# Two attention layers of a conditioned sequence block: normalized x turned by block loads and VectorE

## The chip, the cores and the metric

One Trainium2 chip, one of its cores. The metric is the device time of one execution in microseconds (us), median of three runs. The kernel is written by hand: each engine has its own instruction list, and semaphores order them.

## The reference, cut to what matters

Thirty-two sequences of 256 positions with 256 features go through two residual layers. The first is softmax attention over 16 heads of 16, the second attention with softmaxes over features and positions; behind each stand a normalization scaled and shifted by a condition, a silu and a product.

```python
x = _L0_cond_ref(x, cond, mask_f, ...)      # (32, 256, 256)
x = _L1_cond_ref(x, cond, mask_i, ...)

# _L0_cond_ref
xn = layer_norm(x, norm_w, norm_b)
q = (xn @ q_w + q_b).reshape(Bx, Tx, H, -1)
k = (xn @ k_w + k_b).reshape(Bx, Tx, H, -1)
att = jnp.einsum('bnhl,bmhl->bnmh', q, k)
att = att + (1.0 - mask) * -1000000.0
att = jax.nn.softmax(att, axis=2)
v = ((xn @ v_w + v_b) * src_mask[:, :, None]).reshape(Bx, Tx, H, -1)
y = jnp.einsum('bnmh,bmhl->bnhl', att, v).reshape(Bx, Tx, Dx)
h = layer_norm(y, sb_norm_w, sb_norm_b) * (1.0 + scale) + shift
return x + jax.nn.silu(h) @ out_w + out_b
```

## The kernel before, in words

The first layer runs in 32 turns, `for t in range(B)` on each engine, one sequence entering per turn and each sequence passing through several turns; the second layer follows, with its own turns (`second`). All products that need it are made of high and low parts (`product`, L1512), so most tiles exist twice.

In turn t of the first layer, sequence t is normalized x, turned, and multiplied to q, k and v. VectorE makes its mean and variance (`stats`), GpSimd normalizes (`xnorm`, L432, written as `xn`), TensorE turns it with four transposes into the PSUM bank `psX` (`xturn`, L1668), ScalarE copies the high part out (`xturned`, L677), and VectorE subtracts it for the low part (`xlow`, L1100). TensorE's `qk` (L1680) and `vals` (L1691) then multiply, and their results go through the same bank `psX`. GpSimd splits q and k into parts (`split`, L469: one operation for the high part, one for the low), and SyncE lays the parts out by heads with DMAs (`parts`, L304).

The scores of a sequence are made twice: first with its queries as rows, for the maxima (`rowmax`, units R0 to R7 of a turn; VectorE's `reduce`, L1093, one for each unit, eight in a turn), later with its keys as rows, for the softmax (`scores`, units S0 to S7; ScalarE takes the exponentials). R and S units share three pairs of PSUM banks in the order of the list `UNITS`, so each unit waits until the one three places before it has been read (`freed_pair`, L1572). The order on TensorE is R0 R1 S0, xturn, S1 R2 S2, q product, S3 R3 R4 S4 R5 S5 R6, k product, R7 S6 S7, value product, last y transposes, with the products of probabilities and values between. S5 comes three places behind R4.

VectorE's order in a turn is reductions 0 and 1, `xlow`, 2, statistics, 3, one piece `for_later` (L1084: first the film coefficients, from turn 14 on the second layer's weights), 4, statistics, 5, 6, division, 7, division. The reductions of a turn t belong to the sequences t-2 and t-1 (a lag of 13 units), so the one at place 4, the fifth, is the last of sequence t-2. GpSimd's `csplit` (L477) of that sequence waits for it, and stands in GpSimd's order before `vmask`, `xnorm(t + 1)`, the two splits and `xbias`:

```python
            for t in range(B):
                ynorm(t - 5); csplit(t - 2); vmask(t - 1); xnorm(t + 1)
                split(t, 0); split(t, 1); xbias(t + 1)
```

(the tests for the first and last turns are left out here). SyncE issues every DMA of the kernel, in one order. In a turn: the store of biased x (`xstore`), the load of x, the store of normalized y (`ystore`), then the zero fill and the three q DMAs (`parts(t, 0)`), the column maxima (`c_in`), two masks and the three k DMAs (`parts(t, 1)`).

In the second layer a turned operand is made in another way: y is stored to DRAM normalized and in strips, loaded back by four block loads (`yload`, 64 KB each) and turned by one block transpose on VectorE (`yt_`, L1139).

Of the kernel before, what the change touches and what calls it, by code (L numbers as in the profile page):

```python
# [14 lines left out]
B = 32  # L15
# [27 lines left out]
BIASED = 4  # L43
# [42 lines left out]
def bass_cond_seq_kernel(nc, x, cond, mask_f, mask_i, weights, emb, cols, rows, ident_d, diag_d, fill, out):  # L86
# [3 lines left out]
    fd = nc.dram_tensor("y_second", (B, 128, 2 * D), F32, kind="Internal").ap()  # L90
    yd = nc.dram_tensor("y_normed", (B, 128, 2 * D), F32, kind="Internal").ap()

    with ExitStack() as ctx:
# [85 lines left out]
        xo = sb("xo", [128, 2, D])  # L179
# [39 lines left out]
        s_w0, s_w1 = sem("s_w0"), sem("s_w1")  # L219
        s_lw = [sem(f"s_lw{i}") for i in range(3)]  # L220
# [43 lines left out]
        def _(sp):  # L264
# [123 lines left out]
            for t in range(TURNS):  # L388
                if BIASED <= t < B:
                    xstore(t)  # L390
                if ok(t + 2):
                    sp.wait_ge(s_xn, t + 1)
                    xload(t + 2)
                if ok(t - 5):
                    ystore(t - 5)
                if t < RING:
# [5 lines left out]
                if ok(t):  # L402
                    parts(t, 1)
                if t + 1 < RING:
# [22 lines left out]
        def _(g):  # L427
# [4 lines left out]
            def xnorm(n):  # L432
# [11 lines left out]
                if n >= 1:  # L444
                    g.wait_ge(s_xtr, n)
                for k in range(2):
                    ins = g.tensor_scalar(xn[:, k, :], xt[n % 2][:, k, :], nm[:, k:k + 1], rs[:, k:k + 1],
                                          ALU.add, ALU.mult)
                ins.then_inc(s_xn, 1)

# [59 lines left out]
            def xbias(n):  # L510
                if n == BIASED:
                    g.wait_ge(s_ld[3], 16 * LOADS[3])
                else:
# [4 lines left out]
            def hl0_(n):  # L518
# [3 lines left out]
                g.tensor_tensor(hl[0][n % 2].bitcast(F32R), hb[0][n % 2], hh[0][n % 2], ALU.subtract).then_inc(e_hlp, 1)  # L522

# [71 lines left out]
            for t in range(B):  # L595
                if ok(t - 5):
# [59 lines left out]
        def _(a):  # L656
# [20 lines left out]
            def xturned(n):  # L677
                a.wait_ge(s_xtr, n + 1)
                if n >= 1:
                    a.wait_ge(s_vm, n)  # L680
                a.activation(xT[:, :, :].bitcast(F32R), psX[:, :].rearrange("p (k t) -> p k t", k=2),  # L681
                             ACT.Identity).then_inc(s_xT, 1)
# [47 lines left out]
            def xn_(n):  # L730
# [3 lines left out]
                else:  # L734
                    a.wait_ge(s_xtr, B)
# [125 lines left out]

            for t in range(B):
# [1267 lines left out]
```

## Time and profile before

| | |
|---|---|
| median of 3 runs | 878.36 us (878.15 to 881.82) |
| the profiled execution | 877.89 us |
| its span, first to last instruction | 876.1 us |
| busy: TensorE, VectorE, ScalarE, GpSimd | 96%, 89%, 77%, 73% |
| granted TensorE clock | 1.00 of full speed |

The profile is of one execution. Its span is the time from the first to the last instruction of the program; the execution's own time holds 1.8 us around it. PE is TensorE, DVE is VectorE, ACT is ScalarE, POOL is GpSimd and SPq is the queue of SyncE. L1098 is line 1098 of the kernel. Busy shares are averages over two layers with different limits; the first layer fills about the first 500 us. Rows of a timeline tell start, length, engine, line, what is written from what, and how many instructions were merged; in brackets stands the idle time ahead and what ended it.

### The profile page before, as it was taken

Reading aid. Unit: us, or ns where it says so; the run is one execution under the profiler, and the core shown is the slowest. Engines: PE = TensorE matmul, PEld = TensorE weight load, DVE = VectorE, ACT = ScalarE, POOL = GpSimd, SP = SyncE. Lnnn points to the kernel's source line nnn. Section 1 sums busy time; section 2 is a strip of 40 time slices with the busy share of each in tenths; the row PEclk is TensorE's granted clock in tenths of the full one; section 3 lists DMA queues with packets and bytes.
Section 4 is the critical chain, followed back from the end, with each engine's and each line's share of the span. In section 5 each row is a group of like instructions: output and inputs, shape, how many; then the busy total and the mean of one; then the engine's idle time right before and its main releaser. Section 6 shows DMA issues by size and latency. Waiting matters only on the chain.

```text
span 876.1 us, 23654 instructions
## 1 busy us (share of the span) xinstructions
PE 844.8 (96%) x8196; PEld 693.4 (79%) x8196; DVE 780.8 (89%) x1608; ACT 676.8 (77%) x1200; POOL 642.6 (73%) x1123
## 2 busy tenths in 40 slices
PE   5899999999999999999999988999999999999996
PEld 5677777777777777777877557899999999999996
DVE  5789999999999999999999866899999999999976
ACT  2257777767777777777777795899999999999975
POOL 3457677676767677676767247888988898988875
PEclk9999999999999999999999999999999999999999
DMA  8863544545353544545353414244444444445311
GB/s 262 265 201 127 191 150 162 178 152 175 142 195 132 188 152 158 180 152 177 137 191 141 137 54 119 79 149 141 135 138 133 145 134 136 139 134 154 110 32 61
DMA packets 111127, 130.06 MB, mean 148 GB/s; under 512 B 11232, under 2 KB 70592, under 8 KB 110880
## 3 DMA queue, kind: packets, MB, share of 16 engines
q1 hardware_dynamic: 111008, 128.55, 44.6%
q8 instruction: 66, 1.08, 0.5%
q14 instruction: 53, 0.43, 0.2%
HBM read 42.68 MB, written 31.29 MB: 84 GB/s over the span
## 4 chain that ended last, share of the span: by engine, by line
PE 87%; DVE 5%; issue 3%; POOL 2%; ACT 1%; DMA 1%; SPq 0%; DVEq 0%; ACTq 0%; POOLq 0%
PE psX L1518 16%; PE psY L1639 13%; PE psT L1518 10%; PE psM L1518 9%; PE psT L1618 6%; PE psT L1597 5%; PE psY L1518 5%; PE psT L1799 4%; PE psY L1664 3%; PE psM L1618 3%; PE psY L1752 3%; PE psT L1529 3%; PE psM L1597 3%; PE psX L1676 2%; PE psX L1529 1%
## 5 line engine op out<-in xcount | busy, mean ns | idle before, releaser
L1098 DVE TENSOR_REDUCE sb_cm<-psT 128x4 f32<-128x1024 f32 x168 | 202.4, 1215 | 12.6 <-PE psT L1618 12.4
L670 ACT ACTIVATE sb_P<-psT 128x1024 f32<-128x1024 f32 x176 | 177.7, 1025 | 28.2 <-PE psT L1597 13.8
L1639 PE MATMUL psY<-sb_P,sb_Vp 128*17 128x256 f32 x2048 | 129.4, 381 | 1.8 <-DVE sb_yr L1124 1.2
L1098 DVE TENSOR_REDUCE sb_cm<-psM 128x4 f32<-128x1024 f32 x88 | 107.0, 1215 | 7.5 <-PE psM L1618 7.5
L1518 PE MATMUL psX<-sb_xT,sb_W0h 128*128 128x256 f32 x488 | 93.7, 294 | 1.0 <-ACT sb_qp L689 0.9
L670 ACT ACTIVATE sb_P<-psM 128x1024 f32<-128x1024 f32 x80 | 82.0, 1024 | 12.9 <-PE psM L1597 6.8
L1639 PEld LDWEIGHTS psY<-sb_P,sb_Vp 128*17 128x17 f32 x2048 | 50.2, 97 | 47.7 <-issue 4.7
L474 POOL TENSOR_TENSOR sb_qp<-sb_qp 128x512 fp32r<-128x512 f32 x64 | 82.1, 1282 | 5.3
L1618 PE MATMUL psT<-sb_Ks,sb_Qs 64*128 64x256 f32 x672 | 74.6, 304 | 2.4 <-DVE sb_cm L1098 2.2
L1518 PEld LDWEIGHTS psX<-sb_xT,sb_W0h 128*128 128x128 f32 x488 | 71.4, 192 | 5.6 <-ACT sb_qp L689 1.4
L1597 PE MATMUL psT<-sb_Qs,sb_Ks 64*128 64x256 f32 x704 | 73.9, 294 | 1.6 <-ACT sb_P L670 1.4
L456 POOL TENSOR_SCALAR sb_ve<-sb_mv 128x2 f32<-128x2 f32 x32 | 7.3, 229 | 91.0 <-DVE sb_mv L1132 90.8
L1618 PEld LDWEIGHTS psT<-sb_Ks,sb_Qs 64*128 64x128 f32 x672 | 50.2, 185 | 26.7 <-issue 12.2
L681 ACT ACTIVATE sb_xT<-psX 128x512 fp32r<-128x512 f32 x32 | 19.1, 597 | 61.4 <-PE psX L1676 61.4
L1597 PEld LDWEIGHTS psT<-sb_Qs,sb_Ks 64*128 64x128 f32 x704 | 52.6, 185 | 17.0 <-DVE sb_cm L1098 9.5
L531 POOL TENSOR_TENSOR sb_rs<-sb_ve,sb_ph 128x2 f32<-128x2 f32 x63 | 58.0, 921 | 5.2
L689 ACT ACTIVATE sb_qp<-psX,sb_bq 128x256 f32<-128x256 f32 x122 | 51.1, 472 | 13.6 <-PE psX L1518 9.8
L1518 PE MATMUL psX<-sb_xT,sb_W0l 128*128 128x256 f32 x244 | 48.9, 282 | 0.0
L1799 PE MATMUL psT<-sb_BD,sb_v 128*128 128x136 f32 x256 | 37.9, 291 | 3.9 <-DVE sb_BD L1217 2.9
L464 POOL TENSOR_SCALAR sb_Yn<-sb_yr,sb_nm,sb_rs 128x256 f32<-128x256 f32 x64 | 39.1, 618 | 3.3
L1664 PE MATMUL psY<-sb_ident,sb_yT 128*128 128x128 f32 x256 | 38.8, 274 | 2.7 <-DVE sb_yr L1124 1.4
L471 POOL TENSOR_SCALAR sb_qp<-sb_qp 128x512 fp32r<-128x512 f32 x64 | 40.0, 625 | 1.8 <-ACT sb_qp L689 1.8
(210 smaller groups left out, 2554.3 us busy)
## 6 DMA issues: line engine op xcount, KB each, us to landing
sb_Qs<-sb_qp SPq DMA_DIRECT2D x96, 256.0 KB
sb_Ks<-sb_qp SPq DMA_DIRECT2D x96, 256.0 KB
sb_xt<-in_x SPq DMA_DIRECT2D x32, 256.0 KB, 3.1
y_normed<-sb_Yn SPq DMA_DIRECT2D x32, 256.0 KB, 2.0
sb_u<-y_normed SPq DMA_DIRECT2D x128, 64.0 KB, 2.5
out<-sb_v SPq DMA_DIRECT2D x31, 256.0 KB, 2.4
x_biased<-sb_xo SPq DMA_DIRECT2D x28, 256.0 KB, 2.8
sb_u<-x_biased SPq DMA_DIRECT2D x28, 256.0 KB, 3.1
```

The source lines that it names most:

```text
L471: g.tensor_scalar(qp[w][:, 0, :, :].bitcast(F32R), qp[w][:, 1, :, :], 1.0, 0.0, ALU.mult, ALU.add)\
L474: g.tensor_tensor(qp[w][:, 1, :, :].bitcast(F32R), qp[w][:, 1, :, :], qp[w][:, 0, :, :], ALU.subtract)\
L531: g.tensor_tensor(rs[:, k], ve[:, k], ph[:, :], ALU.pow).then_inc(e_rs[l], 1)
L670: a.activation(P[G % 4][:, :], pairs[place["S", n, g][0]][:, :], ACT.Exp).then_inc(s_ex, 1)
L689: ins = a.activation(qp[w][:, 1, o, :], home("qk"[w], n)[:, T * o:T * o + T], ACT.Identity, bias=bq[:, 2 * w + o:2 * w + o + 1])
L1098: v.tensor_reduce(cm[n % 2][:, 4 * j:4 * j + 4], scores, AX.X, ALU.max, negate=True).then_inc(s_mx, 1)
L1518: ins = pe.matmul(dst, part(lhs[a], d, o), part(rhs[b], d, r), start=(m == 0), stop=(m == 5))
L1597: ins = pe.matmul(pair[:, c:c + 256], Ks[n % RING][p:p + 64, g, 128 * m:128 * m + 128].bitcast(F32R), Qs[n % RING][p:p + 64, g, :].bitcast ...
L1618: ins = pe.matmul(pair[:, c:c + 256], Qs[n % RING][p:p + 64, j, 128 * k:128 * k + 128].bitcast(F32R), Ks[n % RING][p:p + 64, j, :].bitcast ...
L1639: ins = pe.matmul(psY[32 * j:32 * j + 17, y0:y0 + T], Vp[n % RING][:, m, 4 * gr + j, :], Pj[:, c0:c0 + 256], start=(m == 0), stop=(m == 1))
L1664: ins = pe.transpose(psY[:, 128 * q:128 * q + 128], yT[n % 2][:, q, 128 * k:128 * k + 128], ident[:, :])
L1799: ins = pe.matmul(R[i][:, 256 * f:256 * f + 136], qe[n % 2][:, f, 128 * i:128 * i + 128], BD[:, 2 * (n % 2) + f, :], start=True, stop=True)
```

## The change

From sequence 6 (`BY_BLOCK`) on, normalized x is not turned by TensorE. GpSimd's `xnorm`, now a sequence further ahead (`xnorm(t + 2)`), writes it in strips to `xs`; SyncE stores it to DRAM (`nstore`) ahead of the q and k DMAs and loads it back in four blocks (`nblocks`) behind them, into the one tile `xB`; VectorE turns it with one block transpose (`xturn`) between reductions 3 and 4 of the turn before its use, into the one tile `xF`. ScalarE makes the high part from `xF`, and GpSimd the low part (`xlow`, first in its turn). TensorE's last y transposes of a turn come ahead of the value product, and VectorE's division with them. The weights of the second layer are scaled and rounded in steps by GpSimd and ScalarE, as pieces of turns 10 to 27 and 11 to 23, and no more by VectorE. Statistics and x loads run a sequence further ahead. `xo` is the tile `xn`; biased x goes through DRAM from sequence 8 on, not 4, and the bias of sequences 0 to 7 is added in the second layer.

```diff
-BIASED = 4
+BY_BLOCK = 6
+BIASED = 8
...
+            def nstore(n):
+                sp.wait_ge(s_xn, n + 1)
+                sp.dma_start(xnd[n], xs[:, :, :, :, :].rearrange("p a i k c -> p (a i k c)")).then_inc(s_nd, 16)
+
+            def nblocks(n):
+
+                sp.wait_ge(s_nd, 16 * (n - BY_BLOCK + 1))
+                if n > BY_BLOCK:
+                    sp.wait_ge(s_xf, n - BY_BLOCK)
+                by_block = xnd[n].rearrange("(b s) (a e) -> a s b e", s=32, a=4)
+                tile = xB[:, :, :].rearrange("p k t -> p (k t)").rearrange("p (b e) -> p b e", b=4)
+                for q in range(4):
+                    sp.dma_start(tile[32 * q:32 * q + 32, :, :], by_block[q]).then_inc(s_nb, 16)
...
             for t in range(TURNS):
-                if BIASED <= t < B:
-                    xstore(t)
-                if ok(t + 2):
+                if BIASED <= t + 1 < B:
+                    xstore(t + 1)
+                if ok(t + 2) and t < BY_BLOCK - 1:
                     sp.wait_ge(s_xn, t + 1)
                     xload(t + 2)
+                if ok(t + 3) and t >= BY_BLOCK - 1:
+                    sp.wait_ge(s_xn, t + 2)
+                    xload(t + 3)
                 if ok(t - 5):
                     ystore(t - 5)
+                if t + 2 == BY_BLOCK:
+                    sp.wait_ge(s_xn, t + 2)
+                    xload(t + 3)
+                if ok(t + 2) and t + 2 > BY_BLOCK:
+                    nstore(t + 2)
...
                 if ok(t):
                     parts(t, 1)
+                if t + 2 == BY_BLOCK:
+                    nstore(t + 2)
+                if ok(t + 2) and t + 2 >= BY_BLOCK:
+                    nblocks(t + 2)
...
+                if n > BY_BLOCK:
+                    g.wait_ge(s_nd, 16 * (n - BY_BLOCK))
+                elif 1 <= n < BY_BLOCK:
                     g.wait_ge(s_xtr, n)
                 for k in range(2):
...
+                        ins = g.tensor_scalar(xs[:, :, :, k, :].rearrange("p a i c -> p i a c"),
+                                              xt[n % 2][:, k, :].rearrange("p (i a c) -> p i a c", i=2, a=4),
+                                              nm[:, k:k + 1], rs[:, k:k + 1], ALU.add, ALU.mult)
                 ins.then_inc(s_xn, 1)
+
+            def xlow(n):
+                g.wait_ge(s_xT, n + 1)
+                g.wait_ge(s_vm, n)
+                g.tensor_tensor(xT2[:, :, :].bitcast(F32R), xF[:, :, :], xT[:, :, :], ALU.subtract).then_inc(s_xl, 1)
...
+            def for_later(t):
+                i, part = divmod(t - 10, 2)
+                if 0 <= i < 6 and part == 0:
...
+                    g.tensor_scalar(w, w, col[:, 1, i % 2:i % 2 + 1], 1.0, ALU.mult, ALU.mult).then_inc(s_ws, 1)
+                if 1 <= i < 7 and part:
...
+                    g.tensor_tensor(W1l[:, i // 2, i % 2, :].bitcast(F32R), W[1][i // 2][:, i % 2, :],
+                                    W1h[:, i // 2, i % 2, :], ALU.subtract).then_inc(s_w1, 1)
+                elif 24 <= t < 28:
...
             def second(t):
                 if ok(t - 1):
                     rs_(t - 1, 0, e_xn)
+                if t < BIASED:
+                    xb_(t)
...
             for t in range(B):
+                if t >= BY_BLOCK:
+                    xlow(t)
+                if BIASED <= t + 1 < B:
+                    xbias(t + 1)
+                for_later(t)
                 if ok(t - 5):
                     ynorm(t - 5)
                 if ok(t - 2):
                     csplit(t - 2)
                 if ok(t - 1):
                     vmask(t - 1)
-                if ok(t + 1):
+                if t + 1 < BY_BLOCK:
                     xnorm(t + 1)
+                elif ok(t + 2):
+                    xnorm(t + 2)
                 if ok(t):
                     split(t, 0)
                     split(t, 1)
-                if BIASED <= t + 1 < B:
-                    xbias(t + 1)
+                if t + 2 == BY_BLOCK:
+                    xnorm(t + 2)
...
             def xturned(n):
-                a.wait_ge(s_xtr, n + 1)
+                if n < BY_BLOCK:
+                    a.wait_ge(s_xtr, n + 1)
+                    src = psX[:, :].rearrange("p (k t) -> p k t", k=2)
+                else:
+                    a.wait_ge(s_xf, n - BY_BLOCK + 1)
+                    src = xF[:, :, :]
                 if n >= 1:
                     a.wait_ge(s_vm, n)
...
+            def xturn(n):
+
+                v.wait_ge(s_nb, 64 * (n - BY_BLOCK + 1))
+                if n > BY_BLOCK:
+                    v.wait_ge(s_xl, n)
+                v.transpose(xF[:, :, :].rearrange("p i t -> p (i t)").rearrange("p (q b s) -> p b q s", q=4, b=4),
+                            xB[:, :, :].rearrange("p k t -> p (k t)").rearrange("p (b q c) -> p b q c", b=4, q=4))\
+                    .then_inc(s_xf, 1)
...
                 maxima(t, 3)
-                if t >= 4:
-                    for_later(t - 4)
+                if t >= BY_BLOCK and ok(t + 1):
+                    xturn(t + 1)
+                if 4 <= t < 14:
+                    film(t - 4)
                 maxima(t, 4)
-                if t >= 1 and ok(t + 1):
+                if 1 <= t < BY_BLOCK - 1:
                     stats(t + 1, 1)
+                elif t >= BY_BLOCK - 1 and ok(t + 2):
+                    stats(t + 2, 1)
...
+                if t >= BY_BLOCK:
+                    divide(t - 4, 1)
+                if t + 1 == BY_BLOCK:
+                    xturn(t + 1)
                 if ok(t):
                     vbias(t)
-                if ok(t - 4):
+                if ok(t - 4) and t < BY_BLOCK:
                     divide(t - 4, 1)
...
             def qk(n, w):
                 if w == 0:
                     pe.wait_ge(s_xl, n + 1)
+                    if n >= BY_BLOCK:
+                        pe.wait_ge(s_vb, n)
...
                 scores(t, 0)
-                if ok(t):
+                if t < BY_BLOCK:
                     xturn(t)
...
-                if ok(t):
-                    vals(t)
-                if ok(t - 4):
+                if t >= BY_BLOCK:
+                    yturn(t - 4, 1)
+                vals(t)
+                if 4 <= t < BY_BLOCK:
                     yturn(t - 4, 1)
```

## Rows read from the trace of the kernel before

**Rows 1.** The page: busy us (share of the span) and instructions of each engine.

```profile
PE 844.8 (96%) x8196; PEld 693.4 (79%) x8196; DVE 780.8 (89%) x1608; ACT 676.8 (77%) x1200; POOL 642.6 (73%) x1123
```

**Rows 2.** Timeline of POOL, the split of the maxima in turns 5 and 30.

```profile
82.50 0.22 POOL L483 TENSOR_SCALAR sb_cx<-sb_cm 128x32 fp32r<-128x32 f32 x1 [0.32 <-DVE sb_cm L1098]
...
461.96 0.22 POOL L483 TENSOR_SCALAR sb_cx<-sb_cm 128x32 fp32r<-128x32 f32 x1 [0.25 <-DVE sb_cm L1098]
```

**Rows 3.** Timeline of PE, one turn; bare numbers are start and length in us.

```profile
386.17 0.43 PE L1597 MATMUL psT<-sb_Qs,sb_Ks 64*128 64x256 f32 x4
...
392.75 0.66 PE L1676 MATMUL psX<-sb_ident,sb_xn 128*128 128x128 f32 x4
393.33 1.92 PE L1639 MATMUL psY<-sb_P,sb_Vp 128*17 128x256 f32 x32
...
396.09 0.50 PE L1518 MATMUL psX<-sb_xT,sb_W0h 128*128 128x256 f32 x2
```

**Rows 4.** Timeline of DVE, the same turn and the next one.

```profile
384.83 1.21 DVE L1098 TENSOR_REDUCE sb_cm<-psT 128x4 f32<-128x1024 f32 x1
...
398.49 1.23 DVE L1098 TENSOR_REDUCE sb_cm<-psT 128x4 f32<-128x1024 f32 x1 [0.22 <-PE psT L1618]
399.63 0.42 DVE L1078 CAST sb_Woh<-sb_Wo 128x512 fp32r<-128x512 f32 x1
399.96 1.22 DVE L1098 TENSOR_REDUCE sb_cm<-psT 128x4 f32<-128x1024 f32 x1
```

**Rows 5.** Timeline of the queue of SP, the turn before.

```profile
375.64 1.19 SPq L317 DMA_DIRECT2D sb_Qs<-sb_qp  x2
377.01 0.53 SPq L319 DMA_DIRECT2D sb_Qs<-sb_qp  x1
...
381.24 0.60 SPq L340 DMA_DIRECT2D x_biased<-sb_xo  x1
381.88 0.45 SPq L266 DMA_DIRECT2D sb_xt<-in_x  x1
385.91 0.32 SPq L327 DMA_DIRECT2D y_normed<-sb_Yn  x1
386.27 0.59 SPq L314 DMA_DIRECT2D sb_Qs<-sb_zero  x1
```

**Rows 6.** Groups of DVE by line; then its timeline in turn 7.

```profile
L1139 DVE STREAM_TRANSPOSE sb_yF<-sb_u 128x512 f32<-128x512 f32 x32 | 22.4, 701 | 0.0
...
111.25 0.23 DVE L1052 TENSOR_SCALAR sb_FA<-sb_sc,sb_col 128x32 f32<-128x32 f32 x1
111.39 0.25 DVE L1054 SCALAR_TENSOR_TENSOR sb_FB<-sb_sc,sb_col,sb_ev 128x32 f32<-128x32 f32 x1
111.55 1.22 DVE L1098 TENSOR_REDUCE sb_cm<-psT 128x4 f32<-128x1024 f32 x1
```

**Rows 7.** Groups by line: xcount | busy us, mean ns | idle before, releaser.

```profile
L474 POOL TENSOR_TENSOR sb_qp<-sb_qp 128x512 fp32r<-128x512 f32 x64 | 82.1, 1282 | 5.3
...
L464 POOL TENSOR_SCALAR sb_Yn<-sb_yr,sb_nm,sb_rs 128x256 f32<-128x256 f32 x64 | 39.1, 618 | 3.3
...
L447 POOL TENSOR_SCALAR sb_xn<-sb_xt,sb_nm,sb_rs 128x256 f32<-128x256 f32 x62 | 34.1, 556 | 3.4
...
L681 ACT ACTIVATE sb_xT<-psX 128x512 fp32r<-128x512 f32 x32 | 19.1, 597 | 61.4 <-PE psX L1676 61.4
```

**Rows 8.** Timeline of POOL, the same turn.

```profile
383.16 0.23 POOL L456 TENSOR_SCALAR sb_ve<-sb_mv 128x2 f32<-128x2 f32 x1 [2.98 <-DVE sb_mv L1132]
...
386.13 0.22 POOL L483 TENSOR_SCALAR sb_cx<-sb_cm 128x32 fp32r<-128x32 f32 x1 [0.25 <-DVE sb_cm L1098]
...
389.11 1.09 POOL L447 TENSOR_SCALAR sb_xn<-sb_xt,sb_nm,sb_rs 128x256 f32<-128x256 f32 x2
...
392.85 1.27 POOL L474 TENSOR_TENSOR sb_qp<-sb_qp 128x512 fp32r<-128x512 f32 x1
```

**Rows 9.** Queue of SP in the second layer; landing of line 349.

```profile
641.38 1.83 SPq L349 DMA_DIRECT2D sb_u<-y_normed  x4
...
DMA to landing us min/median/max: 2.0/2.5/4.3
```

More of the change, by code:

```diff
@@ L178, in bass_cond_seq_kernel @@
         yF = [sb(f"yF{i}", [128, 2, T]) for i in range(2)]
-        xo = sb("xo", [128, 2, D])
+        xo = xn
+        xs = sb("xs", [128, 4, 2, 2, 32])
+        xB, xF = (sb(n, [128, 2, T]) for n in ("xB", "xF"))
         W = [[w[:, n, :, :] for n in range(3)] + [Wo[l][:, :, :]] for l, w in enumerate((W0, W1))]
@@ L219, in bass_cond_seq_kernel @@
         s_w0, s_w1 = sem("s_w0"), sem("s_w1")
+        s_ws, s_wh, s_woh = sem("s_ws"), sem("s_wh"), sem("s_woh")
+        s_nd, s_nb, s_xf = sem("s_nd"), sem("s_nb"), sem("s_xf")
         s_lw = [sem(f"s_lw{i}") for i in range(3)]
@@ L512, in xbias @@
                     g.wait_ge(s_ld[3], 16 * LOADS[3])
+                    g.wait_ge(s_xtr, BY_BLOCK)
                 else:
@@ L677, in xturned @@
             def xturned(n):
-                a.wait_ge(s_xtr, n + 1)
+                if n < BY_BLOCK:
+                    a.wait_ge(s_xtr, n + 1)
+                    src = psX[:, :].rearrange("p (k t) -> p k t", k=2)
+                else:
+                    a.wait_ge(s_xf, n - BY_BLOCK + 1)
+                    src = xF[:, :, :]
                 if n >= 1:
                     a.wait_ge(s_vm, n)
-                a.activation(xT[:, :, :].bitcast(F32R), psX[:, :].rearrange("p (k t) -> p k t", k=2),
-                             ACT.Identity).then_inc(s_xT, 1)
+                a.activation(xT[:, :, :].bitcast(F32R), src, ACT.Identity).then_inc(s_xT, 1)
             def qk(n, w):
@@ L734, in xn_ @@
                 else:
-                    a.wait_ge(s_xtr, B)
+                    a.wait_ge(s_xtr, BY_BLOCK)
+                    a.wait_ge(s_xs, 16 * (B - BIASED))
                 for i in range(2):
@@ L860, in gathered, with for_later @@
                 ins.then_inc(p_act, 1)
+            def for_later(t):
+                i, part = divmod(t - 11, 2)
+                if 0 <= i < 6 and part == 0:
+                    a.wait_ge(s_ws, i + 1)
+                    a.activation(W1h[:, i // 2, i % 2, :].bitcast(F32R), W[1][i // 2][:, i % 2, :], ACT.Identity)\
+                        .then_inc(s_wh, 1)
+                elif t in (12, 14):
+                    l = t // 2 - 6
+                    a.activation(Woh[l][:, :, :].bitcast(F32R), Wo[l][:, :, :], ACT.Identity).then_inc(s_woh, 1)
             for t in range(B):
@@ L864, in _ @@
                     xturned(t)
+                for_later(t)
                 if t == 0:
@@ L1375, in _ @@
                 maxima(t, 1)
-                if ok(t) and t not in RAMP:
+                if t < BY_BLOCK and t not in RAMP:
                     xlow(t)
@@ L1387, in _ @@
                 maxima(t, 3)
-                if t >= 4:
-                    for_later(t - 4)
+                if t >= BY_BLOCK and ok(t + 1):
+                    xturn(t + 1)
+                if 4 <= t < 14:
+                    film(t - 4)
                 maxima(t, 4)
-                if t >= 1 and ok(t + 1):
+                if 1 <= t < BY_BLOCK - 1:
                     stats(t + 1, 1)
+                elif t >= BY_BLOCK - 1 and ok(t + 2):
+                    stats(t + 2, 1)
                 maxima(t, 5)
@@ L1718, in k_ @@
                     pe.wait_ge(s_yd, 8 * (B - 1) + 6)
-                    pe.wait_ge(s_w1, 12)
+                    pe.wait_ge(s_w1, 6)
                 pe.wait_ge(e_xl, n + 1)
```

42 lines of the change are left out of this document (16 added, 26 removed).

## The prediction, made before the changed kernel ran

> **What bounds the kernel now.** First the page's busy line [rows 1]: TensorE is busy for 96% of the span, VectorE for 89%. Such a share says which engine to doubt, not what a turn waits for, so the next thing is the length of a turn. GpSimd's split of the column maxima runs once a turn: in turn 5 it starts at 82.50 and in turn 30 at 461.96 [rows 2], so 25 turns take 379.46 us, 15.18 each. Then the timeline of one turn on each engine. On TensorE [rows 3] the four transposes of x take 0.58 us of the turn (392.75 to 393.33). The score unit S5 starts at 386.17; it writes the PSUM pair that the fifth reduction of the turn on VectorE reads until 386.04 [rows 4]. So two things nearly coincide: TensorE without a gap, and a loop through PSUM: the fifth reduction ends, S5 may start, TensorE goes once round to the fourth row maximum, VectorE reduces that (from 398.49), does the odd piece of work that stands there, and does the fifth again. By rows this loop is 12.45 + 1.14 + 0.33 + 1.22 = 15.14 us [rows 4]. Last the queue of SyncE [rows 5], which issues every DMA one after another: the six for q and k of one sequence, with three small ones among them, go from 375.64 to 381.24, some 0.6 us for each. Today nothing waits for the end of that queue.
>
> **What the change does, part by part.** From the sixth sequence on, TensorE's four transposes go: 0.58 us a turn less, 14.60 if nothing else held the turn. In VectorE's turn the subtraction that made the low part of x goes to GpSimd, the pieces of the second layer's weights (0.33 [rows 4]) go to GpSimd and ScalarE, and a block transpose of 128x512 comes between the fourth and the fifth reduction. The one that stands in the second layer takes 0.70 [rows 6]; an operation here starts 0.09 before the one ahead ends (399.63 against 398.49 + 1.23 [rows 4]), so 0.61. The PSUM loop becomes 12.45 - 0.58 + 1.14 + 0.61 + 1.21 = 14.83. In turns 6 to 13 the film pieces stay behind the transpose, 0.30 more (111.25 to 111.55 [rows 6]).
>
> On GpSimd the low part of x costs 1.28 (the same shape [rows 7]) and one weight piece a turn about half that, against idle time of 2.98 a turn [rows 8]; the price fits, but the order matters, as the subtraction follows the last split of the turn before. From the end of the fifth reduction to the end of that split are 8.08 us (386.04 to 394.12 [rows 4, 8]); with 0.12 for normalized x written in strips (two at 618 against 556 ns [rows 7]) and 1.28 it is 9.48, then TensorE's q product to the fourth reduction, 2.40 (396.09 to 398.49 [rows 3, 4]), then 1.14 + 0.61 + 1.21: 14.84.
>
> At nothing I cost ScalarE's eight roundings of weights: about 0.6 each, hidden in the 61.4 / 32 = 1.9 us a turn that it waited for the transposes [rows 7], 4.8 us if that cover were gone. Also the x loads and stores that come earlier in SyncE's queue: it stands idle from 382.33 to 385.91 [rows 5]; two issues more ahead of the rest would cost 1.2 a turn without it. The new order of TensorE's last y transposes and the value product costs no work; where VectorE's division is late, TensorE waits in time that the loops leave it. Sequences 4 to 7 now take x straight from the input, and GpSimd adds their bias in the second layer, four operations of 1.28 [rows 7]: between 0 (hidden) and 5.1 us (none hidden). I take 1.0, nearer nothing, as GpSimd is busy for 73% of the span [rows 1]. Turn 31 has no transpose ahead: -0.6.
>
> **The step that decides** is the way of normalized x through DRAM. Every turn issues five DMAs more on SyncE: one store of normalized x ahead of the q and k group, and four block loads behind it, which fill the one tile that VectorE's transpose of the next turn reads. Followed from the end of the fifth reduction, which GpSimd's split waits for:
> - GpSimd to the end of normalized x: 4.16 (386.04 to 390.20 [rows 4, 8]), with the strips 4.28;
> - SyncE sees it: 0.03, a guess from its quick answers; the store's issue 0.36 (385.91 to 386.27), the zero fill 0.63 (0.59 and 0.04 between issues) [rows 5];
> - the q and k group 5.60, less the 0.14 that it waited for the low part of q at 377.01 (now ready by the time SyncE is there): 5.46 [rows 5];
> - to the start of the fourth block load 0.64 (an issue behind that group, 381.24 to 381.88 [rows 5]) and twice 0.47 (four in 1.83 in the second layer [rows 9]): 1.58;
> - its landing, 2.5, the median of 128 loads of this form; the rows span 2.0 to 4.3 [rows 9];
> - VectorE answers in 0.09 (as GpSimd did, 386.04 to 386.13 [rows 4, 8]), transposes, 0.61, and does the fifth reduction, 1.21.
>
> Sum: 4.28 + 1.02 + 5.46 + 1.58 + 2.5 + 1.91 = 16.75 us. Each link waits for the one before and the loop closes once a turn, so this is the turn's length: the blocks land 14.84 after one fifth reduction, while the fourth reduction of the next turn is over 13.0 after it (12.45 - 0.58 + 1.14). VectorE stands idle for 1.9 us, and with it the fifth reduction, S5 and all that TensorE has behind S5.
>
> The transposes that wait so are those of turns 6 to 30: 25 x (16.75 - 15.18) = 39.3, and 8 x 0.30 = 2.4 for the film pieces, which lie in this loop too; with 1.0 - 0.6 at the edges 42.1 us. The profiled execution took 877.89 (its span 876.1 and 1.8 around it), 0.47 under the median of the runs, so 920.0 there and 920.5 against the median.
>
> The price that no row shows is this landing in this place. Ends: a landing of 2.0, issues of 0.47 behind the group and no cost of the strips make 15.96 a turn, 901 us; 4.3 makes 18.55, 965. I take 2.5, since it is the middle of the loads of this form, and let the case's own range end at a landing of 3.4, halfway to the longest: 17.65, 943 us.
>
> The Trainium skill's page "DMA: Bandwidth & Descriptors", section "Anatomy of one DMA", fits a transfer as some 2.0 us fixed and bytes over 436 GB/s; an estimate from it for 64 KB is 2.15 us, and by it the turn would be 16.40 and the run about 912.
>
> **Rivals.** *The PSUM loop sets the turn (faster).* If the blocks land before 13.0, the turn is 14.84 by the loops worked out above, 15.14 with film pieces: 17 x 0.34 + 8 x 0.04 - 0.4 = 5.7 us gained, 873. The point from which it decides is the queue of SyncE: it would have to be 1.9 us shorter, some 0.14 for each of its fourteen issues. For it: four issues of the second layer take 0.47 each [rows 9]. Against it: the group's times stem from the same stage and the same shapes [rows 5]. The Trainium skill states the rule that speaks so, on the same page under "Issuing engines are not separate DMA queues": the sequencer's time to initiate a DMA is usually small relative to the DMA itself. Were it small here, this loop would not bind and the 873 would follow; issues of about 0.6, fourteen in a row, against one landing of 2.5 say otherwise in this place.
>
> *TensorE sets it (faster by more).* If S5 never waits, 25 x 0.58 + 0.6 less the 1.0 in the second layer: 864. Against it: S5 starts only 0.13 after the fifth reduction already today [rows 3, 4].
>
> *Nothing gained.* The change then does less than it says: TensorE gives up 0.58, and what comes between the fourth and fifth reductions returns just that, 878. For it: the loop of today, 15.14, has room for neither.
>
> *Slower by more.* The blocks land in 3.4 to 4.3 because the k group is still moving: 943 to 965.
>
> **How the numbers follow.** The queue loop has 0.76: 0.72 within 901 to 943 and 0.04 above; its links are all rows of this stage, save the landing. The PSUM loop has 0.12, TensorE 0.06, nothing gained 0.06. A measurement of this kernel can tell about 0.5%, 4.4 us. Faster by more than that: TensorE's case and 0.07 of the PSUM loop's, 0.13; within it the other 0.05 and the case of nothing gained, 0.11; slower 0.76. The range goes down from 943 to 876, so that it takes in the case of nothing gained: 0.72 + 0.06 and a little of the PSUM loop's, 8 in 10. The likeliest case's own is 901 to 943.
>
> **What would show it.** Right: the splits of the maxima 16.8 us apart in turns 14 to 30 and 17.1 in 6 to 13; VectorE idle for 1.9 us a turn before the transpose, ended by the DMA of the blocks; TensorE idle some 2 us a turn, most of it before S5, ended by the reduction; SyncE's issues solid from the store to the fourth block load. Wrong: turns of 14.6 to 14.9 with VectorE not waiting for a DMA; or long turns whose waits end with GpSimd's low part of x, which would name another loop.

## The result, and the profile after

The changed kernel takes 917.69 us (median of 10 runs, 914.21 to 921.84) against 878.62 for the kernel before beside it: 1.043 times as long, interval 1.041 to 1.045. The forecast was 920.5. The profiled execution took 917.05 us, its span is 915.3. The ratios below leave out the one execution that ran in a slow state, the profiled one of the first run with the block loads ahead of the k parts (1571.92 us; the median of that run's four holds it).

First the turns. The split of the column maxima on GpSimd marks them, as in [rows 2]. Timeline of POOL after, that split in turns 5 and 30:

```profile
83.20 0.22 POOL L529 TENSOR_SCALAR sb_cx<-sb_cm 128x32 fp32r<-128x32 f32 x1 [0.33 <-DVE sb_cm L1161]
...
498.41 0.22 POOL L529 TENSOR_SCALAR sb_cx<-sb_cm 128x32 fp32r<-128x32 f32 x1 [2.48 <-DVE sb_cm L1161]
```

25 turns in 415.21 us, 16.61 each, against 379.46 and 15.18. Of the 39.2 us by which the span grew, 35.75 lie in these turns. What filled them shows in the windows: busy time of each engine in just this stretch of the kernel after, then the granted clock of TensorE, the share of the DMA engines and GB/s:

```profile
83.20:498.41 415.21, 379.11 (x4331) 284.25 (x4329) 347.89 (x566) 286.26 (x409) 310.39 (x516) 0.98 0.53 181
```

The same stretch of before:

```profile
82.50:461.96 379.46, 379.46 (x4429) 286.76 (x4429) 353.59 (x584) 282.11 (x401) 274.11 (x476) 1.00 0.46 163
```

TensorE, without a gap before, is idle for 415.21 - 379.11 = 36.1 us after: the loss is idle time. Its busy time hardly fell although the transposes are gone; in the kernels below that have no stretch at half clock in these turns it is 370, and here 13.7 us of the stretch were at half clock (last section). What ended the idle time is told by the costliest groups on the page of after (times and mean | idle before, releaser):

```profile
L1682 PE MATMUL psT<-sb_Qs,sb_Ks 64*128 64x256 f32 x704 | 76.2, 301 | 24.3 <-DVE sb_cm L1161 22.7
...
L1682 PE MATMUL psM<-sb_Qs,sb_Ks 64*128 64x256 f32 x320 | 35.7, 301 | 13.1 <-DVE sb_cm L1161 13.0
L1175 DVE STREAM_TRANSPOSE sb_xF<-sb_xB 128x512 f32<-128x512 f32 x26 | 18.4, 708 | 32.0 <-DMA sb_xB<-x_normed 32.0
```

TensorE's score units wait for VectorE's reductions (22.7 + 13.0), and VectorE's block transpose waits 32.0 us for the block loads. In turns 6 to 30 every wait of TensorE over 0.2 us ends with unit S5, which starts 0.03 ahead of the split: it waits for the fifth reduction. So the wait is handed on from DMA to VectorE to TensorE. Now one turn, to be read against [rows 4, 5, 8]. Timeline of DVE after:

```profile
411.85 1.23 DVE L1161 TENSOR_REDUCE sb_cm<-psM 128x4 f32<-128x1024 f32 x1 [0.23 <-PE psM L1703]
414.70 0.71 DVE L1175 STREAM_TRANSPOSE sb_xF<-sb_xB 128x512 f32<-128x512 f32 x1 [1.63 <-DMA sb_xB<-x_normed]
415.34 1.19 DVE L1161 TENSOR_REDUCE sb_cm<-psT 128x4 f32<-128x1024 f32 x1
...
430.81 0.71 DVE L1175 STREAM_TRANSPOSE sb_xF<-sb_xB 128x512 f32<-128x512 f32 x1 [1.14 <-DMA sb_xB<-x_normed]
431.45 1.18 DVE L1161 TENSOR_REDUCE sb_cm<-psT 128x4 f32<-128x1024 f32 x1
```

GpSimd in between, from the split to normalized x in strips (POOL after):

```profile
416.61 0.22 POOL L529 TENSOR_SCALAR sb_cx<-sb_cm 128x32 fp32r<-128x32 f32 x1 [2.41 <-DVE sb_cm L1161]
...
419.59 1.09 POOL L487 TENSOR_SCALAR sb_xs<-sb_xt,sb_nm,sb_rs 128x256 f32<-128x256 f32 x2
```

And SyncE's queue, from the store to the four block loads (SPq after):

```profile
420.71 0.32 SPq L331 DMA_DIRECT2D x_normed<-sb_xs  x1
421.07 0.59 SPq L322 DMA_DIRECT2D sb_Qs<-sb_zero  x1
421.70 1.21 SPq L325 DMA_DIRECT2D sb_Qs<-sb_qp  x2
422.96 0.60 SPq L327 DMA_DIRECT2D sb_Qs<-sb_qp  x1
...
426.62 0.60 SPq L327 DMA_DIRECT2D sb_Ks<-sb_qp  x1
427.33 1.98 SPq L341 DMA_DIRECT2D sb_xB<-x_normed  x4
```

Read along the three: the fifth reduction ends at 416.53, the strips at 420.68; SyncE issues without a pause until 429.31; the blocks have landed by 430.8, the transpose starts, and the next fifth reduction ends at 432.63, 16.10 later. VectorE's fourth reduction was long done: it waited 1.14 us, and 1.63 the turn before.

How long a block load took to land, over all 104 of them (by the source line of the loads, after):

```profile
who waited for it (us, times):
  DVE sb_xF L1175: 32.0, 21
...
DMA to landing us min/median/max: 1.8/2.1/3.3
```

In 18 of the 25 turns the last block lands 14.1 to 14.7 us after the split, in seven 14.9 to 15.6. In these seven it is the landing that is long (the longest of the four takes 2.6 to 3.3 us); the last issue starts as early as in the others in five of them (12.2 to 12.6 after the split), at 12.9 in two.

### The profile page after: what moved, and what is told of

Read it like the earlier page. It is cut to its first block, busy times and chain, and to the rows that moved or that the text cites. A ratio compares the mean times of both kernels' runs of the same rounds, so it can differ in the third digit from the quotient of the medians.

```text
span 915.3 us, 23646 instructions
## 1 busy us (share of the span) xinstructions
PE 846.5 (92%) x8092; PEld 691.8 (76%) x8092; DVE 775.0 (85%) x1590; ACT 679.3 (74%) x1208; POOL 679.0 (74%) x1165
## 4 chain that ended last, share of the span: by engine, by line
PE 45%; SPq 18%; POOL 13%; DVE 10%; issue 7%; DMA 5%; ACT 1%; POOLq 0%; DVEq 0%; ACTq 0%
PE psT L1603 9%; PE psM L1603 8%; SPq L325 5%; DMA sb_xB<-x_normed 5%; DVE sb_cm L1161 5%; PE psX L1603 5%; PE psY L1603 4%; SPq L341 3%; PE psT L1886 3%; SPq L327 3%; PE psT L1614 3%; PE psY L1839 3%; POOL sb_xs L487 3%; PE psY L1724 2%; SPq L319 2%
## 5 line engine op out<-in xcount | busy, mean ns | idle before, releaser
L1682 PE MATMUL psT<-sb_Qs,sb_Ks 64*128 64x256 f32 x704 | 76.2, 301 | 24.3 <-DVE sb_cm L1161 22.7
L1603 PE MATMUL psX<-sb_xT,sb_W0h 128*128 128x256 f32 x488 | 96.0, 300 | 0.0
L1703 PE MATMUL psT<-sb_Ks,sb_Qs 64*128 64x256 f32 x672 | 77.0, 312 | 3.3 <-DVE sb_cm L1161 1.9
L529 POOL TENSOR_SCALAR sb_cx<-sb_cm 128x32 fp32r<-128x32 f32 x32 | 7.0, 218 | 84.4 <-DVE sb_cm L1161 84.4
L766 ACT ACTIVATE sb_qp<-psX,sb_bq 128x256 f32<-128x256 f32 x122 | 50.9, 471 | 16.4 <-PE psX L1603 13.4
L595 POOL TENSOR_TENSOR sb_rs<-sb_ve,sb_ph 128x2 f32<-128x2 f32 x63 | 53.9, 856 | 5.3
L774 ACT ACTIVATE sb_ct<-psY 64x128 fp32r<-64x128 f32 x32 | 8.7, 270 | 62.6 <-PE psY L1736 62.6
L1682 PE MATMUL psM<-sb_Qs,sb_Ks 64*128 64x256 f32 x320 | 35.7, 301 | 13.1 <-DVE sb_cm L1161 13.0
L1175 DVE STREAM_TRANSPOSE sb_xF<-sb_xB 128x512 f32<-128x512 f32 x26 | 18.4, 708 | 32.0 <-DMA sb_xB<-x_normed 32.0
L1749 PE MATMUL psY<-sb_ident,sb_yT 128*128 128x128 f32 x256 | 41.4, 286 | 2.7 <-DVE sb_yr L1196 1.3
L1603 PE MATMUL psM<-sb_Woh,sb_v 128*128 128x256 f32 x256 | 41.8, 286 | 0.0
```

The source lines that it names most:

```text
L595: g.tensor_tensor(rs[:, k], ve[:, k], ph[:, :], ALU.pow).then_inc(e_rs[l], 1)
L766: ins = a.activation(qp[w][:, 1, o, :], home("qk"[w], n)[:, T * o:T * o + T], ACT.Identity, bias=bq[:, 2 * w + o:2 * w + o + 1])
L1603: ins = pe.matmul(dst, part(lhs[a], d, o), part(rhs[b], d, r), start=(m == 0), stop=(m == 5))
L1682: ins = pe.matmul(pair[:, c:c + 256], Ks[n % RING][p:p + 64, g, 128 * m:128 * m + 128].bitcast(F32R), Qs[n % RING][p:p + 64, g, :].bitcast ...
L1703: ins = pe.matmul(pair[:, c:c + 256], Qs[n % RING][p:p + 64, j, 128 * k:128 * k + 128].bitcast(F32R), Ks[n % RING][p:p + 64, j, :].bitcast ...
L1749: ins = pe.transpose(psY[:, 128 * q:128 * q + 128], yT[n % 2][:, q, 128 * k:128 * k + 128], ident[:, :])
```

## The experiments

| what is changed | us, median | ratio to before, interval |
|---|---|---|
| the weights' move alone, on the kernel before | 881.68 | 1.000 (0.998 to 1.002) |
| the change without the weights' move | 929.99 | 1.056 (1.054 to 1.058) |
| zero fill ahead of the store | 910.35 | 1.035 (1.030 to 1.040) |
| one block load of four | 897.88 | 1.021 (1.019 to 1.023) |
| four block loads of a quarter size | 912.1 | 1.037 (1.034 to 1.040) |
| block loads ahead of the k parts | 894.26; 892.33 | 1.015 (1.011 to 1.018); 1.014 (1.011 to 1.017) |
| block loads issued by ScalarE | 906.52 | 1.031 (1.027 to 1.035) |
| that, transpose a reduction earlier, bias from 6 | 896.1 | 1.019 (1.016 to 1.021) |
| transpose behind the eighth reduction | 884.44 | 1.005 (1.003 to 1.007) |
| that, y statistics a turn later | 875.11 | 0.995 (0.994 to 0.997) |
| that, bias from sequence 6 | 874.96 | 0.994 (0.992 to 0.995) |

The edits are on the changed kernel, where nothing else is said. A turn is the mean of turns 5 to 30.

**The weights' move, alone and taken out.** On the kernel before: GpSimd's and ScalarE's `for_later` as in the change, VectorE left with

```diff
-                if t >= 4:
-                    for_later(t - 4)
+                if 4 <= t < 14:
+                    film(t - 4)
```

> The kernel before with only the second layer's weights moved to GpSimd and ScalarE; x is turned by TensorE. Queue theory: TensorE has no gap in these turns, so nothing is gained and nothing lost, 878 to 879 us. If moving the weights were part of the loss, it would be slower here, by up to 5 us.

Turn 15.17 against 15.18. The pieces cost nothing where they go and gave nothing where they were. The other way round, on the changed kernel, GpSimd's and ScalarE's pieces are taken out and VectorE makes the weights behind the transpose:

```diff
-                if 4 <= t < 14:
-                    film(t - 4)
+                if t >= 4:
+                    for_later(t - 4)
```

> The change with the second layer's weights left on VectorE, as pieces behind the block transpose (0.33 us each). Queue theory: from turn 14 on these pieces stand in the loop (transpose, piece, fifth reduction), so 17 turns are 0.33 longer: 917.7 + 5.6 = 923 us, turns 13 to 30 at 16.8 on average. Rival (VectorE's wait or TensorE's idle time takes them up): 918 us, turns unchanged at 16.5.

12.3 us above the changed kernel: the rival falls, as the pieces do lengthen the loop, but the size is twice what was expected. The shortest turns grew by about 0.3 (16.1 to 16.4); the rest comes with blocks that landed later than 14.7 us after the split in 14 of 25 turns, against 7 (in the profiled execution, 935.31 us, the longest of the four). In four of the 14 the last load was issued late, 13.2 to 13.7 after the split, and in these turns TensorE's granted clock was 0.50 for 3.3 to 6.2 us; in the others one of the landings mostly took 2.5 to 3.6. Turns 5 to 30 hold 27.3 us at half clock, against 13.7 in the changed kernel. Whether the late blocks made the clock fall or the falls made the blocks late is not shown. So the loss does not come from the weights' move: alone it costs nothing, and without it the change loses more.

**How long the queue is, and how long the landing.** The zero fill of q moved out of the loop, ahead of the wait for normalized x:

```diff
                 if ok(t + 2) and t + 2 > BY_BLOCK:
+                    zeros(t)
                     nstore(t + 2)
```

> The zero fill is issued ahead of the store of normalized x instead of behind it, so one issue of 0.63 us leaves the loop and the same DMAs are made. Queue theory: the turn is 0.63 shorter in 25 turns, 15.8 us, the run near 902. Rivals (VectorE's work, GpSimd's low part of x): no change, near 918.

7.3 us less, about half of it. The queue of the loop, SPq of this run:

```profile
420.60 0.32 SPq L336 DMA_DIRECT2D x_normed<-sb_xs  x1
421.24 1.19 SPq L330 DMA_DIRECT2D sb_Qs<-sb_qp  x2
422.56 0.53 SPq L332 DMA_DIRECT2D sb_Qs<-sb_qp  x1
...
426.83 1.98 SPq L346 DMA_DIRECT2D sb_xB<-x_normed  x4
```

From the store to the first block load are 6.23 us, where they were 6.62 (420.71 to 427.33 after): SyncE now waits for GpSimd's parts of q, 0.32 between 420.92 and 421.24. A zero fill issued in the loop had covered that; the saving is 0.39, not 0.63, and 25 times that is 9.8 us, near the 7.3 measured. (The profiled execution, 917.12 us, is the longest of its four: 20.5 us of its turns 5 to 30 were at half clock.)

Next the number of loads against their bytes. One block load of the same 64 KB; the other three quarters of the tile keep what the first use put there (rows of another sequence, so the output differs):

```diff
-                for q in range(4):
+                for q in range(4 if n == BY_BLOCK else 1):
```

> From sequence 7 on only the first of the four block loads is made, 64 KB and one issue; three quarters of the transposed tile stay those of sequence 6. Queue theory: three issues of about 0.5 leave the loop, 1.5 us a turn, 25 turns, the run near 880. Rival, bytes: the saving is that of three quarters of the bytes, and the run with four quarter loads saves the same.

And four loads of 16 KB, with the same parts of the tile left as they were:

```diff
-                    sp.dma_start(tile[32 * q:32 * q + 32, :, :], by_block[q]).then_inc(s_nb, 16)
+                    sp.dma_start(tile[32 * q:32 * q + 32, 0:b, :], by_block[q][:, 0:b, :]).then_inc(s_nb, 16)
```

> From sequence 7 on each of the four block loads moves a quarter, 16 KB; four issues as before, three quarters of the transposed tile stay those of sequence 6. Queue theory: no issue leaves the loop, only a landing may be a little shorter, the run stays within 5 us of 918. Rival, bytes: as much is saved as with one load of 64 KB.

Both load a quarter of the bytes: with three issues fewer 19.8 us less, with four small ones 5.6. The bytes are worth little, the issues most. That the single load didn't reach 880 has two parts. The first is its landing, by its source line:

```profile
  DVE sb_xF L1175: 13.2, 11
...
DMA to landing us min/median/max: 1.8/2.3/4.0
```

In most turns the block lands 12.8 to 13.7 us after the split, about when VectorE wants it, and in six 14.6 to 15.0, with a landing of 3.6 or more; VectorE waited 13.2 us in 11 turns. With three issues gone the queue is just short enough that a late landing decides. The second is TensorE's clock: in four turns, each right behind one of the six, its granted clock is 0.50 for 3.4 us. There the block has landed by 13.0 to 13.7 and the transpose doesn't wait for it, but the turn takes 16.4 to 17.0, some 1.5 us more than the undisturbed ones.

**Another place in the queue.** The block loads ahead of the masks and the k parts:

```diff
+                if ok(t + 2) and t + 2 > BY_BLOCK:
+                    nblocks(t + 2)
                 if ok(t):
                     parts(t, 1)
                 if t + 2 == BY_BLOCK:
                     nstore(t + 2)
-                if ok(t + 2) and t + 2 >= BY_BLOCK:
                     nblocks(t + 2)
```

> The block loads are issued ahead of the masks and the k DMAs, which takes 3.0 us of issues out of the loop and puts 2.0 ahead of k. Queue theory: the loop would be 13.5 and no longer hold; the PSUM loop does, 14.8 us a turn (15.1 with film pieces), the run near 874; at most 3 us more if the later k is missed by the row maxima. Rivals (VectorE's work, GpSimd's low part of x): near 918.

It came out 20 us above that, and its rows are of the execution of 1571.92 us, so the same kernel ran again:

> The same kernel as the run with the block loads ahead of the masks and the k parts (894.3 us, without a usable profile), taken again for its rows. Queue theory in its narrow form (only the landing of the blocks counts): VectorE waits for no block, the turn is that of the next loop, and something else than the blocks holds about 15.7 us a turn. Theory of the moved lateness: the k parts, now issued some 2 us later, land after unit R5 or S0 of the next turn wants them, and TensorE waits there for a DMA of the k parts. Rival: the blocks, moved among the q parts that are still landing, take 3 us or more to land and VectorE still waits for them.

Now the blocks land 10.9 to 12.5 us after the split, VectorE's transpose never waits for them, and the good turns take 14.87. The mean is 15.48, and the waits of this run's TensorE (us in total, times, longest) name the rest:

```profile
PE psT L1704 <- issue: 11.3, 11, 2.0
...
PE psM L1704 <- issue: 5.1, 7, 1.7
```

Line 1704 is the row maxima, the first to read a sequence's q and k. One of these waits on PE, and then SPq ahead of it:

```profile
410.90 0.51 PE L1704 MATMUL psT<-sb_Ks,sb_Qs 64*128 64x256 f32 x4 [1.79 <-issue]
```

```profile
404.91 1.23 SPq L325 DMA_DIRECT2D sb_Ks<-sb_qp  x2
406.19 0.61 SPq L327 DMA_DIRECT2D sb_Ks<-sb_qp  x1
```

The k parts went out until 406.80, and the first unit that reads them started at 410.90. Their landing has no row, so that the unit waited for it is argued, not shown. It fits: 16.4 us of such waits against 25 x (15.48 - 14.87) = 15.3. The lateness had moved from the blocks to the k parts.

**Another queue.** The four block loads issued by ScalarE, not SyncE, behind its high part of x:

```diff
                 if ok(t):
                     xturned(t)
+                if t >= BY_BLOCK and ok(t + 1):
+                    ablocks(t + 1)
```

> The four block loads of every sequence from the seventh on are issued by ScalarE right behind its copy of x, not by SyncE behind k; bytes, landings and VectorE's order are the same. Queue theory: the blocks land some 12 us after the fifth reduction and the PSUM loop holds the turn, 14.8 us (15.1 with film pieces), the run near 875. Rival, the transfers themselves are slow: the same bytes still have to land, the run stays within a few us of 918.

And, with that, the transpose ahead of the fourth reduction instead of behind it, and the bias of sequences 6 and 7 in the first layer again:

```diff
-BIASED = 8
+BIASED = 6
...
+                if t >= BY_BLOCK and ok(t + 1):
+                    xturn(t + 1)
                 maxima(t, 3)
-                if t >= BY_BLOCK and ok(t + 1):
-                    xturn(t + 1)
```

> Blocks from ScalarE's queue, the block transpose ahead of the fourth reduction instead of behind it, and x through DRAM from sequence 6 on, so that two bias operations less stand in the second layer. Theory: the transpose fills time in which VectorE waits for row maxima anyway, S5 waits no more, TensorE sets 14.6 us a turn; with 1 us saved in the second layer the run is near 866. Rival, VectorE's total work holds the turn wherever the transpose stands, as the turn of 15.24 with the late transpose suggests: 880 or more.

Both missed by 30 us. In the first run VectorE's transpose never waits for the blocks; they land 10.9 to 13.8 us after the split and it starts at 13.4 to 16.8. The loop through the queue no longer holds the turn. What TensorE waited for in turns 5 to 30 of that run (us in total, times, longest):

```profile
PE psT L1692 <- ACT sb_P L743: 12.6, 16, 2.1
PE psM L1692 <- ACT sb_P L743: 6.4, 8, 2.1
PE psT L1692 <- DVE sb_cm L1171: 1.1, 4, 0.3
```

Its score units wait 19.0 us for ScalarE's exponentials, and no more than 1.4 for the reductions. In the second run they wait 14.8 us for the exponentials, and the transpose 12.4 for the blocks. ScalarE's timeline in the second run:

```profile
392.31 2.38 ACTq L756 DMA_DIRECT2D sb_xB<-x_normed  x4
394.79 1.03 ACT L743 ACTIVATE sb_P<-psT 128x1024 f32<-128x1024 f32 x1 [2.06 <-PE psY L1734]
```

The exponential behind the issues starts 0.10 after they end (392.31 + 2.38 = 394.69), and ScalarE did no work for 2.06 us before it: the issues took ScalarE's own time, ahead of exponentials that TensorE waits for. Then the blocks of this run, by the line of their loads:

```profile
  DVE sb_xF L1185: 12.4, 14
...
DMA to landing us min/median/max: 2.3/3.3/4.9
```

The split of this turn starts at 386.19, so the last issue starts about 7.9 us behind it (392.31 + 2.38 - 0.6), 4.4 earlier than in SyncE's queue. But the loads land in 3.3 instead of 2.1, beside the q and k DMAs that SyncE issues meanwhile, and the transpose of this turn, at 398.82, stands 12.6 behind the split: 1.6 of the 4.4 are left (2.4 in the median of 25 turns, where the last block lands at 12.0 and not 14.4). That the transfers hold each other up is argued from this; no run takes the q parts away. Nor does a run part the two costs, ScalarE's time and the landing, and four turns of the first run, 18.0 to 18.7 us long, hold 3.4 us at half clock each.

**Another place on VectorE.** The transpose behind the eighth reduction:

```diff
-                if t >= BY_BLOCK and ok(t + 1):
-                    xturn(t + 1)
...
                 maxima(t, 7)
+                if t >= BY_BLOCK and ok(t + 1):
+                    xturn(t + 1)
```

> The block transpose moves behind the eighth reduction of the turn, nothing else. Queue theory (the loop from the fifth reduction through SyncE's queue to the block transpose sets the turn): the blocks now land some 5 us before they are wanted, VectorE doesn't wait for them, the turn falls from 16.6 to TensorE's own 14.6 us, the run to about 867 us. Rival, VectorE has too much work: the same work is still there each turn, so the turn stays near 16.6 and the run near 918. Rival, GpSimd's low part of x holds the q product: no change either, near 918.

The wait for the blocks is gone, with the blocks landing just as late as in the changed kernel (14.1 to 15.7 after the split), so it was the place of their use that made them late. VectorE's and GpSimd's work is the same as in the changed kernel, so neither set the 16.6. But the turn is 15.24, not 14.6. TensorE of this run:

```profile
396.90 0.51 PE L1682 MATMUL psM<-sb_Qs,sb_Ks 64*128 64x256 f32 x4
397.82 0.50 PE L1703 MATMUL psT<-sb_Ks,sb_Qs 64*128 64x256 f32 x4 [0.41 <-DVE sb_cm L1161]
```

And VectorE ahead of it:

```profile
391.94 1.22 DVE L1161 TENSOR_REDUCE sb_cm<-psM 128x4 f32<-128x1024 f32 x1
393.07 0.70 DVE L1175 STREAM_TRANSPOSE sb_xF<-sb_xB 128x512 f32<-128x512 f32 x1
393.69 0.38 DVE L1202 BATCH_NORM_STATS2 sb_st<-sb_yr 128x6 f32<-128x256 f32 x1
394.11 0.18 DVE L1204 BATCH_NORM_AGGREGATE sb_mv<-sb_st 128x2 f32<-128x6 f32 x1
...
396.55 1.22 DVE L1161 TENSOR_REDUCE sb_cm<-psT 128x4 f32<-128x1024 f32 x1
398.37 1.22 DVE L1161 TENSOR_REDUCE sb_cm<-psT 128x4 f32<-128x1024 f32 x1 [0.60 <-PE psT L1703]
```

From the eighth reduction to the second of the next turn VectorE has no gap, unit R2 waits 0.41 for its end, and right after it VectorE itself idles 0.60. So the 0.52 us of statistics (393.69 to 394.21) were moved behind the third reduction of the next turn:

```diff
-                if ok(t - 4):
+                if ok(t - 4) and t < BY_BLOCK:
                     ystats(t - 4, 0)
...
+                if t > BY_BLOCK:
+                    ystats(t - 5, 0)
                 if ok(t - 5):
                     ystats(t - 5, 1)
```

> The block transpose stands behind the eighth reduction of the turn, as in the run with the late transpose (884.4 us, turn 15.24), and the statistics of the first half of y, which stood right behind it, now stand in the next turn behind the third reduction, where VectorE waited for TensorE (0.60, 0.21 and 0.20 us in a turn). Theory (with the transpose late, the turn was VectorE's own chain from the eighth reduction to the second of the next turn, and unit R2 waited 0.41 us for it): the chain is 0.50 us shorter, R2 waits no more, the turn is 14.8 to 14.9 and the run 874 to 876 us, under the kernel before. Rival (TensorE's work, or the path from GpSimd's normalization to the q product, held the 15.24): 884 us, with the idle time only moved.

As expected: 875.11 us, 0.5% under the kernel before and beyond its interval. Turns 5 to 30 of this run by windows:

```profile
83.56:455.98 372.42, 370.28 (x4327) 277.77 (x4327) 344.44 (x564) 285.86 (x409) 310.01 (x516) 1.00 0.59 201
```

The turn is 14.90, and TensorE idles 2.1 us in 25 turns: it is the bound again.

The last one adds the bias of two sequences more in the first layer:

```diff
-BIASED = 8
+BIASED = 6
```

> The run with late transpose and moved statistics, and the bias of sequences 6 and 7 added again in the first layer (GpSimd's addition, the store of biased x and the load), so that two of the four additional bias operations in the second layer go. If these operations cost what the second layer's excess suggests (2.3 us over sequences 4 to 8 for four), the run is 1.1 us below the run without this edit; if GpSimd hides them in the second layer, equal within 0.5 us.

Not told apart: 0.15 us less, with intervals of about 1.5 us either way. In its trace the second layer's part is 0.95 shorter (from the last split to the end 373.94 against 374.89), but turn 4's split comes 3.16 later (70.77 against 67.61), with TensorE's granted clock twice at 0.50 for 3.4 us ahead of it, where the run without this edit has 1.00. So the 1.1 us show where they were looked for, and the start, ahead of the first turn that this edit changes, hides them in this execution.

## Why the prediction came out as it did

**The deciding step held.** The loop that sets the turn was named as fifth reduction, GpSimd, SyncE's queue, landing, transpose, fifth reduction, and each link stands in the rows of after, in us (the fourth load's start and landing are from the trace's DMA records):

| link | predicted | measured |
|---|---|---|
| to the end of normalized x | 4.28 | 4.15 (416.53 to 420.68) |
| SyncE sees it, store, zero fill | 1.02 | 1.02 (to 421.70) |
| the q and k group | 5.46 | 5.52 (to 427.22) |
| to the start of the fourth block load | 1.58 | 1.66 (to 428.88) |
| its landing | 2.5 | 1.9 (to 430.79) |
| VectorE answers, transpose, reduction | 1.91 | 1.84 (to 432.63) |
| sum | 16.75 | 16.10 |

The experiments bear it out: fewer issues shorten the turn (one load of four), bytes hardly, and with the transpose behind the eighth reduction, all else equal, VectorE waits for no block and 33 of the 39 us are back (884.44).

**Mis-sized: the landing.** I took 2.5 from the second layer's loads [rows 9]; it was 2.1 in the median of all loads (1.9 for the last one of the turn above), with a tail to 3.3. A turn is 16.1 to 16.6 in most, 17.0 to 17.5 in the seven with a late landing, 16.61 in the mean, where 16.75, and 17.05 with film pieces, were forecast. By the estimate that I had set beside it, from the Trainium skill's page "DMA: Bandwidth & Descriptors", section "Anatomy of one DMA", whose fit is of transfers issued by GpSimd, a load of 64 KB lands in 2.15 us; these are issued by SyncE, and the trace's median of 2.1 agrees. The tail is no part of that estimate.

**Mis-sized: the strips and the second layer.** Writing x in strips costs nothing (L487, 1.09 for two, as L447 in [rows 8]). Where GpSimd adds the bias of sequences 4 to 7 the second layer is 2.4 us longer, against my 1.0: four steps of 10.69 to 11.43 us from one of its transposes to the next, instead of 10.42. Another 1.5 lies ahead of it, in a stretch at half clock (below). So 41.7 forecast in the turns were 35.75, and about 0.4 at the edges were 3.4, and the two misses partly cancel in the total.

**The waits.** VectorE waited for the blocks 32.0 us in 21 turns, 1.3 a turn over all 25, where 1.9 was forecast; TensorE 36.1 us, 1.44 a turn, where some 2 was. They are shorter as the landing is.

**Rivals.** The PSUM loop (873) needed a queue 1.9 us shorter. With the block loads ahead of the k parts and the transpose at the same place on VectorE, a good turn is 14.87, close to the 14.83 worked out for that loop. That is no proof of it: TensorE idles for 0.3 us at most in those turns, and 14.87 is also the turn of the run with late transpose and moved statistics, where TensorE is the bound. The fifteen issues from 420.71 to 429.31 take 8.6 us, 0.57 each, against a landing of 2.1. The Trainium skill's page "DMA: Bandwidth & Descriptors" says under "Issuing engines are not separate DMA queues" that the time to initiate a DMA is usually small relative to the DMA itself. For one issue the trace agrees, 0.57 against 2.1; in a row of fifteen, of which the landing follows only the last, the issues are the larger part. The same section of the Trainium skill says that transfers from several engines interleave on the same DMA engines; the loads from ScalarE, landing in 3.3, agree with that but do not prove it. TensorE alone at 14.60 was too low: in the run where it is the bound, its busy time in 25 turns is 370.28, 14.81 a turn, against 379.46. The four transposes gave back 0.37 and not 0.58; busy time has modelled ends, and why the rest stays is open.

**What I got wrong in the experiments.** The late transpose was expected at 867, as if the queue's loop were the only one above 14.6. VectorE's own chain over the turn's end was another, 15.24, which the prediction had never followed, since it took only the loop through the fourth and fifth reduction. And moving loads earlier, in SyncE's order or to ScalarE's, was expected to win its whole time. In SyncE's order it seems to have made the k parts late; on ScalarE it put 2.4 us of issues ahead of exponentials that TensorE waits for, which the expectations had left out.

## What to carry to other kernels

A transfer that closes a loop costs its place in the issuing queue, not only its landing: add the issues ahead of it, here 0.6 us each, and ask whether its user can stand later in its own engine's order before moving the transfer. An engine that computes pays for the issues with its own time, here 2.4 us for four. An engine that was the bound without a gap pays for removed work only if every other loop of the turn, on each engine and across the turn's end, is shorter than its own. After moving one operation, look for the engine that idles right behind a chain that others wait for, as some small operation of that chain usually fits there.

## What was not expected of the hardware

TensorE's granted clock, 1.00 throughout before, fell to 0.50 (the 1.2 GHz level) for 3.4 us four times in the turns of after, each time behind a wait. Windows of after around one of them (PE, PEld, DVE, ACT, POOL busy; granted clock):

```profile
347.00:350.90 3.90, 1.46 (x24) 0.83 (x12) 2.41 (x5) 1.12 (x2) 0.67 (x3) 1.00 0.70 221
350.90:354.30 3.40, 3.40 (x20) 3.27 (x17) 2.17 (x2) 1.43 (x3) 3.03 (x8) 0.50 0.00 0
354.30:358.00 3.70, 3.70 (x39) 3.27 (x39) 3.20 (x8) 2.85 (x5) 3.53 (x5) 1.00 0.59 218
```

TensorE had been idle for 2.44 us of the first window. In those four turns the reductions come late and the transpose waits for no DMA; it starts 0.1 to 0.3 behind the blocks' landing, and the turn is 16.2 to 17.0, as others are: the wait takes up most of the slow stretch. In the run with one block load, where no wait was left to do so, such a stretch cost some 1.5 us a turn. A fifth fall, where the first layer drains (565.9 us), cost about 1.5 us; TensorE's idle times just ahead of it (0.38, 0.92 and 0.90 us) are those of the same place before, where the clock stayed at 1.00, so what tells them apart is open. In six traces (the weights' move alone, zero fill, block loads ahead of the k parts again, transpose a reduction earlier, bias from sequence 6, and the change without the weights' move) such stretches, 3.4 to 6.8 us in all, lie ahead of turn 5's split, and it comes some 1 to 3.5 us later than in the others; a difference of that size between two single executions need not be the edit's. With one block load the landings spread from 1.8 to 4.0 us, more than with four (1.8 to 3.3), which no run here explains.
